# A graph attention loop: the four query products of a quad in a row on TensorE, and the score one step earlier on VectorE

## The chip, the cores and the metric

One core of one Trainium2 chip runs the whole program. The metric is the device time of one launch in microseconds (us). A core has five engines that run side by side, each through its own list of instructions in order: TensorE (PE in the profile, PEld for its weight loads), VectorE (DVE), ScalarE (ACT), GpSimd (POOL) and SyncE (SP). They meet only at semaphores.

## The reference, cut to what matters

The program is a network of four pairs of a graph layer and a feed-forward layer over 6250 nodes and 100000 edges. The change lies in the first graph layer, an attention over edges with four heads of 64 channels:

```python
q = (h @ Wq + bq).reshape(N, H, C)          # N 6250, H 4, C 64
k = (h @ Wk + bk).reshape(N, H, C)
v = (h @ Wv + bv).reshape(N, H, C)
score = jnp.einsum('ehc,ehc->eh', q[dst], k[src]) / np.sqrt(C)
m = jax.ops.segment_max(score, dst, num_segments=N)
ex = jnp.exp(score - m[dst])
denom = jax.ops.segment_sum(ex, dst, num_segments=N)
agg = jax.ops.segment_sum((ex / denom[dst])[:, :, None] * v[src], dst, num_segments=N)
```

## The kernel before

`edge_attend` runs over the edges, sorted by the block of 128 nodes that they point to, in tiles of 128 edges. Four tiles are a quad, and there are 208 quads (832 tiles). Four quads are a group, over which the running maximum of a node is brought up to date. A step of the loop works on many quads at once, each at another stage; the number ahead of each stage in the lists handed to `steps` is its lag, that is how many steps after the quad's first it is done. All engines run the loop unrolled, each with its own list.

The stages of a quad q, by engine:

- POOL, `gather` (line 2715): four indirect transfers bring value and key rows of 128 edges each. It waits for the score of quad q-2, as there are two lanes.
- VectorE, `onehot` (line 2878), step q: a 0/1 matrix that tells which node each edge points to.
- TensorE, `turn_s` (line 2781), step q+1: four transposes of it. ScalarE, `copy_st` (line 2726), step q+2: copies them out of the accumulator memory. There is one such buffer, so the copy waits until the products of quad q-1 are done, and `turn_s` of quad q+1 waits for this copy.
- TensorE, `query` (line 2790), step q+2: for each tile a 128x128 by 128x256 product that spreads the queries of the nodes to the edges.
- VectorE, `score` (multiply in line 2888, reduce in line 2891), step q+4: waits for the gather and for all four products.
- Once in four steps, for the whole group: `flip` (lines 2803 and 2805, TensorE, lag 4) turns the scores, ScalarE's `spread` (line 2741) takes them on; `within`, `across` and `under` (VectorE, lags 5 to 7) scan for the maxima, with small products `meet`, `reach_back` and `lower` (line 2829, lag 7) of TensorE between them; ScalarE's `expo` (lines 2749 and 2751) makes the weights.
- ScalarE, `widen` (line 2757) and `weigh` (line 2766, sixteen scalings, and line 2767), step q+10.
- TensorE, `collect` (line 2838), step q+11: one product a tile, into one of two accumulator buffers (`BK` is 2). Tile t waits until tile t-2 has been added.
- VectorE, `add` (line 2971, and the fade in line 2960 once a group), step q+12: adds each tile's product to its block of nodes.

The order within a step comes from `steps`. It calls every stage's function in the order of the list. One without a `yield` is done at once; one with a `yield` is a generator, of which nothing is done yet. Then the generators take turns, a piece each up to its next `yield`:

```python
turns = [fn(s - lag, (slot - lag) % unroll) for lag, fn in stages if not peeled or 0 <= s - lag < n]
turns = [t for t in turns if t is not None]
while turns:
    turns = [t for t in turns if next(t, turns) is not turns]
```

On TensorE `collect` and `query` are generators, and the other stages are plain. So a step of TensorE before is: `turn_s`, then what there is of `flip`, `meet`, `reach_back` and `lower`, then tiles 0 and 1 of `collect`, two products of `query`, tile 2, the other two products, tile 3. On VectorE `onehot` is plain and comes first; then the multiply, the first add, the first piece of `within`, `across` or `under`, then the reduce, the second add, a piece, the third add, a piece, the fourth add. In the step with the fade, the fade takes the place of the first add and the four adds move back by one turn.

Of the kernel before, what the change touches and what calls it, by code (L numbers as in the profile page):

```python
# [71 lines left out]
def steps(eng, n, stages, lead=4, tail=0, unroll=2, in_order=False):  # L72

    total = n + max(lag for lag, _ in stages)
    if not in_order:  # L80
        stages = sorted(stages, key=lambda s: -s[0])

    def emit(s, slot, peeled):
# [5 lines that stand above are left out]
    rounds = max(0, (n - lead - tail) // unroll)  # L89
    for s in range(min(lead, total)):  # L90
        emit(s, s % unroll, True)
    if rounds:
        with eng.Fori(0, rounds) as i:
            for k in range(unroll):
                emit(i * unroll + (lead + k), (lead + k) % unroll, False)
    for s in range(lead + unroll * rounds, total):
        emit(s, s % unroll, True)
# [1705 lines left out]
def blocks_of(nc, engine, L, q, tiles=Q):  # L1803

    _, vals = nc.values_load_multi_w_load_instructions(L.block[0:1, ds(q * tiles, tiles)], engines=(engine,),
                                                       min_val=0, max_val=T - 1,
                                                       skip_runtime_bounds_check_because="made below T on chip")
    return vals
# [841 lines left out]
def edge_attend(nc, core, L, name, table, queries, acc, scale):  # L2650

    H, W, n, CQ, U, BK = 4, D, L.quads, 4, 14, 2
# [5 lines left out]
    with Phase(nc, name) as ph:  # L2658
        ring = ph.sb("ring", [P, LANE_SETS * Q, LANE])

        def rows(q, a, b):
            at, lane = q // LANE_SETS % LANE_SLOTS * LANE_STEP, q % LANE_SETS * Q
            return ring[:, lane:lane + Q, at + a:at + b]
# [35 lines left out]
        whole = dict(unroll=U, lead=n + 16, in_order=True)  # L2699
# [4 lines left out]
        with nc.Block() as block:  # L2704
            @block.gpsimd
            def _(pool):
                def gather(q, slot):
                    if q >= LANE_SETS:
                        pool.wait_ge(val_ready, q - LANE_SETS + 1)
                    if q >= AWAY:  # L2710
                        pool.wait_ge(out_done, (q - AWAY + 1) * Q)
                    pool.sem_inc(taken, 1)
                    for j in range(Q):
                        t = q * Q + j
                        pool.indirect_dma_start(rows(q, 0, 2 * D)[:, j, :], None, table,  # L2715
                                                bass.IndirectOffsetOnAxis(ap=L.src[:, t:t + 1], axis=0)
                                                ).then_inc(got[q % LANE_SETS], 16)
                steps(pool, n, [(0, gather)], **whole)
# [51 lines left out]
            @block.tensor  # L2770
            def _(pe):
                for k in range(2):
                    pe.matmul(o[0:1, k, 0:half], core.ident[:, P - 1:P], L.dst[:, k * half:(k + 1) * half],
                              start=True, stop=True).then_inc(lasts, 1)

                def turn_s(q, slot):
                    pe.wait_ge(s_ready, q + 1)
                    if q:
                        pe.wait_ge(st_ready, q)
                    for j in range(Q):  # L2780
                        ins = pe.transpose(stp[:, j, :], s4[:, slot, j, :], core.ident_b[:])
                    ins.then_inc(st_turned, 1)

                def query(q, slot):
                    b = blocks_of(nc, mybir.EngineType.PE, L, q)
                    pe.wait_ge(st_ready, q + 1)
                    if q >= 2:
                        pe.wait_ge(prod_own, q - 1)
                    for j in range(Q):
                        ins = pe.matmul(qe[:, q % 2, j, :], st[:, j, :],  # L2790
                                        queries[:, ds(b[j], 1), :].rearrange("p o d -> p (o d)"), start=True, stop=True)
                        if j == 1:
                            yield
                    ins.then_inc(q_done, 1)

                def flip(q, slot):
                    if closes(q):
                        c = q // CQ
                        pe.wait_ge(val_ready, q + 1)
                        if c:  # L2800
                            pe.wait_ge(scanned, c * PER)
                            pe.wait_ge(weight_ready, c)
                        pe.transpose(score_t, val[:, c % 2].rearrange("p h t -> p (h t)"), core.ident[:])
                        pe.wait_ge(copied, c + 1)
                        pe.transpose(dst_t, dst4[:].rearrange("p h t -> p (h t)"), core.ident[:]).then_inc(flipped, 1)

                def meet(q, slot):
                    if closes(q):
                        c = q // CQ
                        pe.wait_ge(scanned, c * PER + 3)  # L2810
                        if c:
                            pe.wait_ge(fade_ready, c)
                        pe.matmul(ends_p[:, :, :, 0], behind[:, 0:1], core.ident[0:RW, 0:RW], start=True, stop=True)
                        pe.matmul(ends_p[:, :, :, 1], ahead[:, P - 1:P], core.ident[0:RW, 0:RW], start=True, stop=True
                                  ).then_inc(met, 1)

                def reach_back(q, slot):
                    if closes(q):
                        c = q // CQ
                        pe.wait_ge(scanned, c * PER + 11)  # L2820
                        for k in range(2):
                            pe.matmul(reach_p[:, k:k + 1], az[:, k, :], core.ones[0:1, 0:1], start=True, stop=True)
                        pe.matmul(fade_p, first[:], drop, start=True, stop=True).then_inc(reached, 1)

                def lower(q, slot):
                    if closes(q):
                        c = q // CQ
                        pe.wait_ge(scanned, (c + 1) * PER)
                        pe.transpose(wp, far[:], core.ident[0:RW, 0:RW]).then_inc(lowered, 1)

                def collect(q, slot):
                    pe.wait_ge(wide_ready, q + 1)
                    pe.wait_ge(weighed, q + 1)
                    for j in range(Q):
                        t = q * Q + j
                        if t >= BK:
                            pe.wait_ge(acc_own, t - BK + 1)
                        pe.matmul(o[:, t % BK, 0:W + H], sf[:, q % 2, j, :], rows(q, 0, W + H)[:, j, :], start=True, stop=True  # L2838
                                  ).then_inc(out_done, 1)
                        if j:  # L2840
                            yield
                steps(pe, n, [(11, collect), (1, turn_s), (2, query), (4, flip), (5, meet), (6, reach_back), (7, lower)], **whole)

            @block.vector
            def _(dve):
# [106 lines left out]
                def add(q, slot):  # L2952
# [12 lines left out]
                    for j in range(Q):  # L2965
# [4 lines left out]
                        a = acc[:, ds(b[j], 1), :]  # L2970
                        dve.tensor_tensor(a, a, o[:, t % BK, 0:W + H].unsqueeze(1), ALU.add).then_inc(acc_own, 1)  # L2971
                        yield
                steps(dve, n, [(4, score), (12, add), (0, onehot), (5, within), (6, across), (7, under)], **whole)

def finish_gnn(nc, core, name, acc, heads, table=None, select=False, beside=None, park=None):
# [1587 lines left out]
```

## Time and profile before

| | |
|---|---|
| median of 3 runs | 9275.9 us (9260.68 to 9276.66) |
| the profiled execution | 9267.7 us, its span 9265.7 us |
| busy share of the span | PE 67%, DVE 66%, POOL 57%, PEld 50%, ACT 34% |
| line 2888, multiply of the score | x208, 1214 ns each |
| line 2891, reduce of the score | x208, 1204 ns each |
| line 2971, add of a tile | x832, 410 ns each |
| line 2790, a half of a query product | x1664, 402 ns each |
| line 2766, a scaling | x3328, 336 ns each |

A product of this type is two MATMUL instructions, so a quad's `query` is eight. In a timeline, instructions of one line that follow on each other are merged: "x4" in a row of line 2790 is two products, "x2" in one of line 2838 is one tile, "x4" of line 2781 is one `turn_s`.
### The profile page before, as it was taken

What the parts mean: (1) busy time and instruction counts of PE and PEld (TensorE: products, weight loads), DVE (VectorE), ACT (ScalarE), POOL (GpSimd) and SP (SyncE); (2) the same over time, 40 slices, a digit from 0 to 9 for tenths busy, and PEclk for the clock granted to TensorE, in tenths of its full rate; (3) what the DMA queues carried; (4) which work ended last, traced back from release to release, by engine and by line L of the source; (5) the groups of instructions that cost most, each with busy time, mean ns of one, the idle gap of its engine ahead of it and who ended that gap; (6) DMA issues with size and microseconds to landing.
All of it is one profiled execution on the core that took longest, in us unless ns stands there. A gap on an engine that the chain in (4) does not pass through costs nothing. (4 is left out here: it accounts for less than half of the span.)

```text
span 9265.7 us, 130668 instructions
## 1 busy us (share of the span) xinstructions
PE 6217.1 (67%) x32165; PEld 4651.1 (50%) x32299; DVE 6129.7 (66%) x16852; ACT 3193.7 (34%) x9297; POOL 5314.8 (57%) x5294
## 2 busy tenths in 40 slices
PE   1366777872398655555788888298567776484399
PEld 0133555552377343444566666276445554373387
DVE  8787888886574766654788888411667776635544
ACT  0123888884322200002233333322244443412322
POOL 0362666664655577773777777466377773442422
PEclk9688999995599877775777777599788887596599
DMA  9413656662265333331111111166533334374365
GB/s 294 143 51 104 174 168 175 173 169 76 90 209 177 119 102 101 100 101 34 9 9 9 9 9 9 56 214 189 180 105 104 104 103 98 129 235 108 102 197 165
DMA packets 685777, 1089.77 MB, mean 118 GB/s; under 512 B 139599, under 2 KB 473511, under 8 KB 684892
## 3 DMA queue, kind: packets, MB, share of 16 engines
q0 software_dynamic: 248352, 553.07, 22.3%
q1 hardware_dynamic: 411052, 476.40, 16.6%
q10 hardware_dynamic: 25744, 53.10, 2.0%
q8 instruction: 250, 4.10, 0.2%
q14 instruction: 379, 3.10, 0.1%
HBM read 864.19 MB, written 226.64 MB: 118 GB/s over the span
## 5 line engine op out<-in xcount | busy, mean ns | idle before, releaser
L4064 POOL DMA_INDIRECT gat_edges_rows<-gat_table,gat_room x1080 | 1081.8, 1002 | 329.3 <-issue 324.2
L2715 POOL DMA_INDIRECT l_edges_ring<-pairs,first_room x832 | 841.5, 1011 | 597.6 <-issue 241.7
L1799 POOL DMA_INDIRECT l_sum_rows<-l_feats,l_sum_ix x832 | 827.2, 994 | 327.0 <-issue 222.4
L2226 PE MATMUL l_sum_o<-l_sum_rows,l_sum_s 128*128 128x256 f32 x1664 | 610.8, 528 | 455.1 <-DVE l_sum_s L2269 216.8
L2766 ACT ACTIVATE l_edges_ring<-l_edges_ring,l_edges_weight 128x64 f32<-128x64 f32 x3328 | 816.4, 336 | 0.0
L3867 ACT ACTIVATE m_ffn_ht<-m_ffn_hp,m_ffn_b1t 128x256 f32<-128x256 f32 x800 | 378.6, 473 | 1178.2 <-PE m_ffn_hp L3835 1177.1
L4231 DVE TENSOR_REDUCE gat_edges_top<-gat_edges_mx 128x4 f32<-128x512 f32 x1080 | 733.9, 683 | 74.6 <-PE gat_edges_mx L4135 71.6
L3845 PE MATMUL m_ffn_yp<-m_ffn_w2b,m_ffn_ht 128*128 128x256 f32 x3200 | 740.1, 384 | 44.2 <-ACT m_ffn_ht L3867 42.9
L3835 PE MATMUL m_ffn_hp<-m_ffn_xt,m_ffn_w1b 128*128 128x256 f32 x3200 | 739.8, 385 | 6.4 <-DVE m_ffn_xt L3882 2.9
L2226 PEld LDWEIGHTS l_sum_o<-l_sum_rows,l_sum_s 128*128 128x128 f32 x1664 | 412.5, 262 | 646.9 <-DVE l_sum_s L2269 320.0
L3845 PEld LDWEIGHTS m_ffn_yp<-m_ffn_w2b,m_ffn_ht 128*128 128x128 f32 x3200 | 592.2, 190 | 155.6 <-ACT m_ffn_ht L3867 44.5
L3835 PEld LDWEIGHTS m_ffn_hp<-m_ffn_xt,m_ffn_w1b 128*128 128x128 f32 x3200 | 607.5, 192 | 107.5 <-ACT m_ffn_ht L3867 15.9
L2838 PE MATMUL l_edges_o<-l_edges_ring,l_edges_sf 128*128 128x260 f32 x1664 | 535.2, 427 | 150.3 <-DVE l_acc L2971 142.7
L2313 DVE TENSOR_TENSOR l_acc<-l_acc,l_sum_o 128x256 f32 x832 | 349.8, 420 | 356.2 <-PE l_sum_o L2226 268.0
L3798 POOL DMA_INDIRECT m_by_node<-m_ffn_ys,m_ffn_home x328 | 327.6, 999 | 421.4 <-issue 328.1
L4135 PE MATMUL gat_edges_mx<-gat_edges_pt,gat_edges_sel 128*128 128x128 bf16 x4320 | 528.9, 259 | 25.2 <-issue 12.0
L4132 PE MATMUL gat_edges_mx<-ident_b,gat_edges_far 128*128 128x512 bf16 x946 | 447.1, 473 | 140.0 <-DVE gat_edges_top L4231 133.3
L4135 PEld LDWEIGHTS gat_edges_mx<-gat_edges_pt,gat_edges_sel 128*128 128x128 bf16 x4320 | 408.1, 116 | 199.2 <-issue 125.8
L4167 PE MATMUL gat_edges_sums<-gat_edges_weighted,gat_edges_sf 128*128 128x20 f32 x2160 | 474.2, 304 | 46.9 <-DVE gat_edges_weighted L4300 41.6
L2393 POOL DMA_INDIRECT x_all<-l_feats,main_room x432 | 423.9, 981 | 131.6 <-issue 125.5
L4167 PEld LDWEIGHTS gat_edges_sums<-gat_edges_weighted,gat_edges_sf 128*128 128x128 f32 x2160 | 433.2, 252 | 66.7 <-issue 65.9
L3882 DVE COPY m_ffn_xt<-m_ffn_xtp 128x512 f32<-128x512 f32 x196 | 135.3, 690 | 498.4 <-PE m_ffn_xtp L3822 496.1
(863 smaller groups left out, 15579.0 us busy)
## 6 DMA issues: line engine op xcount, KB each, us to landing
m_ffn_w1b<-in_L_ffn_W SPq DMA_DIRECT2D x108, 512.0 KB, 4.5
m_ffn_w2b<-in_L_ffn_W SPq DMA_DIRECT2D x108, 512.0 KB
sorted_rows<-count_main_zero ACTq DMA_DIRECT2D x1, 51858.0 KB
m_ffn_xs<-sorted_rows SPq DMA_DIRECT2D x196, 258.0 KB, 3.3
m_ffn_w1b<-in_L_ffn_w SPq DMA_DIRECT2D x32, 1024.0 KB, 6.1
m_ffn_w2b<-in_L_ffn_w SPq DMA_DIRECT2D x32, 1024.0 KB, 5.5
l_proj_taken<-m_by_node SPq DMA_DIRECT2D x42, 768.0 KB, 7.0
m_ffn_b2b<-in_L_ffn_b SPq DMA_DIRECT2D x196, 128.0 KB, 3.2
```

What stands on the lines that cost most here:

```text
L1799: pool.indirect_dma_start(rows[:, j, :], None, table, bass.IndirectOffsetOnAxis(ap=ix[:, j:j + 1], axis=0)).then_inc(sem, 16)
L2226: ins = pe.matmul(o[:, j, 0:R], s4[:, slot % G4 if H else slot, j, :], rhs, start=True, stop=True)
L2715: pool.indirect_dma_start(rows(q, 0, 2 * D)[:, j, :], None, table, bass.IndirectOffsetOnAxis(ap=L.src[:, t:t + 1], axis=0)).then_inc(got[q ...
L2766: act.activation(v, v, ACT.Identity, scale=p[:, h, t0 + j:t0 + j + 1])
L2838: pe.matmul(o[:, t % BK, 0:W + H], sf[:, q % 2, j, :], rows(q, 0, W + H)[:, j, :], start=True, stop=True).then_inc(out_done, 1)
L3835: ins = pe.matmul(hp[:, k % HB, 0:S2], w1b[:, par, c, k * P:(k + 1) * P], xt[:, par, c, :], start=(c == 0), stop=(c == DC - 1))
L3845: ins = pe.matmul(yp[:, par, h, :], ht[:, par, k, h * P:(h + 1) * P], w2b[:, par, k, :], start=(k == 0), stop=(k == HC - 1))
L4064: pool.indirect_dma_start(rows[:, q % RR, j, :], None, table, bass.IndirectOffsetOnAxis(ap=L.src[:, t:t + 1], axis=0)).then_inc(got[q % GS ...
L4132: pe.matmul(out, far[:, q % 2, j, :], core.ident4_b[:].rearrange("p h k -> p (h k)"), start=True, stop=False, skip_group_check=True)
L4135: ins = pe.matmul(out[:, h * P:(h + 1) * P], sel[:, j * H + h, :], pt[:, q % 2, :], start=False, stop=(h == H - 1), skip_group_check=True)
L4167: pe.matmul(sums[:, ds(b[j], 1), :].rearrange("p o r -> p (o r)"), sf[:, q % RW, j, :], wr[:, q % RW, j, :], start=False, stop=True, skip_ ...
L4231: dve.tensor_reduce(top[:, t % RT, :], mx[:, t % BK, :].rearrange("p (h k) -> p h k", h=H), AX.X, ALU.max).then_inc(top_own, 1)
```

## The change

`query` loses its `yield`, and VectorE's `score` has a lag of three instead of four.

```diff
@@ def query(q, slot):
                     for j in range(Q):
                         ins = pe.matmul(qe[:, q % 2, j, :], st[:, j, :],
                                         queries[:, ds(b[j], 1), :].rearrange("p o d -> p (o d)"), start=True, stop=True)
-                        if j == 1:
-                            yield
                     ins.then_inc(q_done, 1)
@@ the list of VectorE
-                steps(dve, n, [(4, score), (12, add), (0, onehot), (5, within), (6, across), (7, under)], **whole)
+                steps(dve, n, [(3, score), (12, add), (0, onehot), (5, within), (6, across), (7, under)], **whole)
```

The list of TensorE stays as it is: `[(11, collect), (1, turn_s), (2, query), (4, flip), (5, meet), (6, reach_back), (7, lower)]`. Without a `yield`, `query` is a plain function there.

## Rows read from the trace of the kernel before

**Rows 1.** Line 2960, once a group: count, least/median/most ns, first and last start.

```profile
L2960 DVE TENSOR_TENSOR l_acc<-l_acc,l_edges_minor x52: 416/418/476, 881.5 to 2123.5; 128x256 f32 x52
```

**Rows 2.** Windows: length, PE, PEld, DVE, ACT, POOL busy, clock, DMA share, GB/s.

```profile
1000.00:2000.00 1000.00, 790.38 (x3782) 572.67 (x3782) 860.96 (x1875) 844.23 (x3258) 661.75 (x654) 0.96 0.61 172
...
4000.00:5000.00 1000.00, 708.95 (x4649) 537.39 (x4704) 688.95 (x2169) 246.41 (x533) 670.39 (x663) 0.73 0.16 30
```

**Rows 3.** Waits within 805 to 2141 us: total us, times, longest.

```profile
ACT l_edges_st L2726 <- PE l_edges_qe L2790: 130.6, 98, 5.6
...
DVE l_acc L2971 <- PE l_edges_o L2838: 108.9, 169, 2.1
...
DVE l_edges_ring L2888 <- PE l_edges_qe L2790: 5.7, 2, 3.6
```

**Rows 4.** Timeline of TensorE, 1400 to 1440 us: start, us, what.

```profile
1410.25 1.91 PE L2790 MATMUL l_edges_qe<-x_all,l_edges_st 128*128 x4
...
1414.43 0.38 PE L2781 MATMUL l_edges_stp<-ident_b,l_edges_s 128*128 128x128 bf16 x4 [0.38 <-ACT l_edges_st L2726]
1414.87 0.27 PE L2829 MATMUL l_edges_turned<-ident,l_edges_far 64*128 64x64 f32 x1
...
1416.93 0.71 PE L2838 MATMUL l_edges_o<-l_edges_ring,l_edges_sf 128*128 128x260 f32 x2
1417.47 1.03 PE L2790 MATMUL l_edges_qe<-x_all,l_edges_st 128*128 x4
1418.39 0.70 PE L2838 MATMUL l_edges_o<-l_edges_ring,l_edges_sf 128*128 128x260 f32 x2
1420.46 0.38 PE L2781 MATMUL l_edges_stp<-ident_b,l_edges_s 128*128 128x128 bf16 x4 [1.36 <-ACT l_edges_st L2726]
...
1420.79 0.27 PE L2805 MATMUL l_edges_turned<-ident,l_edges_dst 128*64 128x128 f32 x1
...
1426.58 0.38 PE L2781 MATMUL l_edges_stp<-ident_b,l_edges_s 128*128 128x128 bf16 x4 [0.76 <-ACT l_edges_st L2726]
...
1436.88 0.38 PE L2781 MATMUL l_edges_stp<-ident_b,l_edges_s 128*128 128x128 bf16 x4 [0.38 <-ACT l_edges_st L2726]
```

**Rows 5.** Timeline of VectorE, 1400 to 1440 us.

```profile
1415.34 1.20 DVE L2888 TENSOR_TENSOR l_edges_ring<-l_edges_ring,l_edges_qe 128x1024 f32<-128x1024 f32 x1
...
1417.93 0.40 DVE L2971 TENSOR_TENSOR l_acc<-l_acc,l_edges_o 128x260 f32 x1
...
1419.24 0.42 DVE L2971 TENSOR_TENSOR l_acc<-l_acc,l_edges_o 128x260 f32 x1 [0.27 <-PE l_edges_o L2838]
1419.58 0.68 DVE L2878 TENSOR_TENSOR l_edges_s<-row,first_room 128x512 bf16<-128x512 f32 x1
1420.47 1.22 DVE L2888 TENSOR_TENSOR l_edges_ring<-l_edges_ring,l_edges_qe 128x1024 f32<-128x1024 f32 x1 [0.21 <-DMA l_edges_ring<-pairs,first_room]
...
1424.01 0.39 DVE L2971 TENSOR_TENSOR l_acc<-l_acc,l_edges_o 128x260 f32 x1
...
1426.91 1.22 DVE L2888 TENSOR_TENSOR l_edges_ring<-l_edges_ring,l_edges_qe 128x1024 f32<-128x1024 f32 x1
...
1429.93 0.40 DVE L2971 TENSOR_TENSOR l_acc<-l_acc,l_edges_o 128x260 f32 x1
...
1432.60 1.20 DVE L2888 TENSOR_TENSOR l_edges_ring<-l_edges_ring,l_edges_qe 128x1024 f32<-128x1024 f32 x1
...
1435.33 0.40 DVE L2971 TENSOR_TENSOR l_acc<-l_acc,l_edges_o 128x260 f32 x1
```

**Rows 6.** Timeline of ScalarE, 1400 to 1440 us.

```profile
1415.18 0.22 ACT L2751 ACTIVATE l_edges_weight<-l_edges_turned 128x64 f32<-128x64 f32 x1 [0.79 <-PE l_edges_turned L2829]
...
1419.74 0.57 ACT L2726 CAST l_edges_st<-l_edges_stp 128x512 f32<-128x512 bf16 x1
...
1421.10 0.27 ACT L2741 ACTIVATE l_edges_far<-l_edges_turned 64x128 f32<-64x128 f32 x1 [0.78 <-PE l_edges_turned L2805]
...
1425.86 0.57 ACT L2726 CAST l_edges_st<-l_edges_stp 128x512 f32<-128x512 bf16 x1
```

## The prediction

> **What bounds the kernel now.** The page puts no single engine ahead over the whole span, so the change must be read from its own stage. I first looked for the loop's period. Line 2960 is executed once in four quads: 52 times, the first at 881.5 us and the last at 2123.5 us [rows 1]. That makes (2123.5 - 881.5)/51 = 24.35 us for a group of four steps, 6.09 us a step, and this is the number to beat. Next comes the busy time by stage: from 1000 to 2000 us VectorE is 861 us busy of 1000, ScalarE 844, TensorE 790, with the clock granted at 0.96 (first row of [rows 2]). So three engines are close together, and a step is set by who waits for whom. The waits in the loop name two that the change aims at: ScalarE's copy of the turned one-hot waits 130.6 us for the query products, and VectorE's adds wait 108.9 us for the collected tile. VectorE's score waits for the query products only 5.7 us in all [rows 3]: at a lag of four the products are nearly always there.
>
> Then the timelines, engine by engine, of one group of four steps. I call the steps by what VectorE does in them besides score, add and one-hot: A (fade and `within`), B (`across`), C (`under`), D (nothing). On TensorE, P is the start of `turn_s`: 1414.43 in C, 1420.46 in D, 1426.58 in A, and 1436.88 in the next C [rows 4]. That undisturbed group takes 22.45 us, against the mean of 24.35: some 1.9 us a group are disturbances (late gathers, stretches of slow clock).
>
> **The change part by part.** No instruction is added or removed, and no transfer. What moves is an order.
>
> *On TensorE.* `query` loses its only yield, so it is no longer a generator. `steps` runs plain functions while it makes the list, in the order of the list, and generators only after that. `query` therefore goes from between the collected tiles to right behind `turn_s`, ahead of `flip`, `meet`, `reach_back` and `lower`, and ahead of the four collected tiles, which now stand in a row too. Removed is the pair of products between tile 2 and tile 3: in D tile 2 starts at 1416.93, the products at 1417.47, tile 3 at 1418.39 [rows 4].
>
> *On VectorE.* The score of a quad comes one step earlier. The products of quad q stand in TensorE's step q+2, and VectorE now scores in step q+3. TensorE's step cannot begin before tile 3 of the step before, and tile 3 waits for the accumulator of tile 1, that is for VectorE's second add (two accumulator buffers). So this ring closes within one step: second add, tile 3, `turn_s`, four query products, multiply, add, reduce, second add. In the kernel before there is a whole step of slack in it. I price it:
>
> - second add's end to tile 3: 0.06 us (1417.93 + 0.40 = 1418.33, tile 3 at 1418.39) [rows 4, 5].
> - tile 3 to what follows on TensorE: 0.54 us (1416.93 to 1417.47, the same tile shape ahead of the products). It stands nowhere unhindered ahead of `turn_s`, which always waits for ScalarE there now.
> - `turn_s` to the first product: not in the trace. The nearest rows are the second `flip` at 0.33 us behind `turn_s` (1420.46 to 1420.79) and `lower` at 0.44 us (1414.43 to 1414.87) [rows 4]. I take 0.44, since the products also need register loads and their own weights; ends are 0.33 and 0.75 us (0.75 is when ScalarE starts behind `lower`, 1415.18 [rows 6]).
> - four products in a row: two take 1.03 us and the next work starts 0.92 us after their start, so 0.92 + 1.03 = 1.95 us.
> - to the multiply, another 0.06 us as above.
>
> From the end of a second add to the multiply: 0.06 + 0.54 + 0.44 + 1.95 + 0.06 = 3.05 us. VectorE without that wait is at the multiply after 2.14 us in the kernel before (1418.33 to 1420.47, of which 0.21 us is a late gather) [rows 5]. From the multiply to the second add's end, by step [rows 5]: D 1418.33 - 1415.34 = 2.99, A 1424.40 - 1420.47 = 3.93, B 1430.33 - 1426.91 = 3.42, C 1435.73 - 1432.60 = 3.13. The ring is 6.04 (D), 6.98 (A), 6.47 (B) and 6.18 (C), 25.67 us a group.
>
> *On ScalarE.* Its wait for the query products goes, because they are now early. But `flip` and `lower` now stand behind four products, and ScalarE's `spread` (line 2741) and `expo` (line 2751) wait for them at the head of its step. Behind each stand `widen`, sixteen scalings and the next copy, and for that copy waits the next `turn_s`. Before: `lower` step from 1414.43 to 1420.46 = 6.03 us, of which ScalarE's work runs without a gap from 1415.18 to the copy's end at 1420.31; `flip` step from 1420.46 to 1426.58 = 6.12 us, ScalarE from 1421.10 to 1426.43 [rows 4, 6]. ScalarE already sets these two. The change puts two times 0.92 us of products ahead of the wait, of which a little was hidden (`lower` also waited for VectorE); I take 1.8 us. That makes 7.83 us and 7.92 us. Both are above the ring's 6.04 and 6.98, so in D and A ScalarE sets the step, and in A's and C's successors the ring does.
>
> Sum: 7.83 + 7.92 + 6.47 + 6.18 = 28.40 us a group. The old disturbances are not simply added: POOL's gathers get more time a step, so late ones hide behind the new wait. A slow clock does not hide, since the products are now on the path. Two products took 1.91 us at 1.2 GHz (1410.25) against 1.03 at 2.4 GHz [rows 4], so four cost 1.76 us more. A granted clock of 0.96 is the slow level in 8% of the time: 4 x 0.08 x 1.76 = 0.56 us a group if the clock stays as it is. 28.96 - 24.35 = 4.61 us, times 52 groups = 240 us. The gathers' cycle (a score frees the lane for the quad after next) has the same two steps as before, so an earlier score by itself buys nothing there.
>
> The profiled execution took 9267.7 us (span 9265.7), within the three runs of before and 8 us under their median, 9275.9. 9267.7 + 240 = 9508 us. With 0.33 and 0.75 us for the open term the two ring steps and the two ScalarE steps all move: 4 x -0.11 and 4 x +0.31 us, -23 and +64 us, so 9485 to 9572.
>
> **The rivals.**
>
> *Only the ring binds* (ScalarE finds slack that I don't see, as when `flip` and `lower` cost it less than the products ahead of them): 25.67 - 24.35 = 1.32, times 52 = +69 us, 9337. For it: the shift of 1.8 us is inferred. Against it: ScalarE's rows have no gap behind line 2741 or 2751.
>
> *The clock falls.* The gaps in TensorE's work grow in D and A. From 4000 to 5000 us, in another loop with TensorE 71% busy, the granted clock is 0.73 (second row of [rows 2]): slow for 54% of the time. With that here: 4 x 0.54 x 1.76 = 3.8 us, 28.40 + 3.8 - 24.35 = 7.85, times 52 = +408 us, 9676. Against it: 0.96 in this loop at 79%. The Trainium skill says in "TensorE: Matmul & The Clock Gate", section "A second HAM failure mode: psum-queue depth-cycling", that a TensorE which idles often between groups of matmuls swings between its two clocks. The second row of [rows 2] agrees with it.
>
> *Faster: VectorE's wait at the adds goes and nothing takes its place.* Tile 3 then follows tile 2 at once, and the 108.9 us of [rows 3] go: 9267.7 - 109 = 9159. It decides where the four products end before VectorE's one-hot does, that is within (1419.58 + 0.68) - 1418.33 = 1.93 us of the second add [rows 5] and not 3.0; that needs a `turn_s` which does not wait for tile 3. The ring speaks against it, as TensorE runs in order. The Trainium skill, "Perfetto Trace Analysis", section "Identifying the Most-Contended Engine", would judge TensorE's headroom by the busy share of its weight loads and look to the most occupied engine first. Here that is 57% for the loads and 86% for VectorE, so by that rule this rival is the likely one; the ring is a matter of order and not of occupancy.
>
> *No change*: the ring's 25.67 or less with all 1.9 us of disturbances swallowed, so that about 24.35 remains, 9268.
>
> **How the numbers follow.** Ring and ScalarE 0.60, ring alone 0.12, falling clock 0.11, faster 0.11, no change 0.06. The predicted time is the first case's, 9508 us; its own range is 9440 to 9575. The range of 8 in 10 takes in the ring alone and the falling clock: 9325 to 9690. Faster by over 0.2% (19 us, about what this kernel's runs can tell): 0.11; within it 0.06; slower 0.83.
>
> **What would show it.** In the profile after: line 2960's 52 executions lie 28 to 30 us apart; VectorE's line 2888 waits for the query products (L2790) some 200 us or more instead of 5.7; ScalarE's line 2726 hardly waits for them; lines 2741 and 2751 wait about 2.4 us each time instead of 0.8; the adds wait less for tile 3. The prediction is wrong if the multiply does not wait, or if lines 2741 and 2751 start as soon after `turn_s` as now.

## The result and the profile after

| | median | runs | ratio to before |
|---|---|---|---|
| before | 9274.34 us | 9260.68 to 9293.37 | |
| after | 9674.62 us | 9650.89 to 9678.64 | 1.0427 (1.0416 to 1.0439) |

The change costs 400 us, 4.3%. It was forecast slower, at 9508 us with a range to 9690; the direction and the range held, the size did not: 240 us were forecast.

The whole loss lies in the loop. Two lines fell out of the file, so the fade of line 2960 [rows 1] and its neighbours have numbers smaller by two on VectorE; the fade that [rows 1] counts is line 2958 after.

```profile
L2958 DVE TENSOR_TENSOR l_acc<-l_acc,l_edges_minor x52: 416/418/426, 889.5 to 2525.3; 128x256 f32 x52
```

(2525.3 - 889.5)/51 = 32.07 us a group, against 24.35. The 7.72 us between them make 402 us in 52 groups, which is the loss. The window of the loop's middle, to be read beside the first row of [rows 2], shows every engine less busy and the clock at 0.85 instead of 0.96:

```profile
1000.00:2000.00 1000.00, 735.00 (x2865) 481.63 (x2865) 659.95 (x1421) 636.01 (x2464) 493.67 (x495) 0.85 0.46 130
```

The waits of the loop, within 805 to 2541 us, beside [rows 3] (us in total, times, longest):

```profile
DVE l_edges_ring L2886 <- PE l_edges_qe L2790: 463.3, 153, 5.5
...
ACT l_edges_far L2741 <- PE l_edges_turned L2803: 230.8, 51, 5.9
...
ACT l_edges_weight L2751 <- PE l_edges_turned L2827: 168.1, 51, 4.2
...
DVE l_acc L2969 <- PE l_edges_o L2836: 56.1, 148, 2.1
...
ACT l_edges_st L2726 <- PE l_edges_qe L2790: 37.0, 33, 7.8
```

What the change aimed at did shrink: the adds wait 56 us instead of 109, the copy 37 instead of 131. In its place VectorE's multiply waits 463 us for the products (5.7 before), and ScalarE waits 399 us at lines 2741 and 2751 (89 before).

One group on TensorE, to be read beside [rows 4]; `turn_s` (L2781) begins each step:

```profile
1377.16 0.38 PE L2781 MATMUL l_edges_stp<-ident_b,l_edges_s 128*128 128x128 bf16 x4 [0.94 <-ACT l_edges_st L2726]
1377.78 3.60 PE L2790 MATMUL l_edges_qe<-x_all,l_edges_st 128*128 x8 [0.24 <-issue]
...
1385.49 0.39 PE L2781 MATMUL l_edges_stp<-ident_b,l_edges_s 128*128 128x128 bf16 x4
1385.72 1.95 PE L2790 MATMUL l_edges_qe<-x_all,l_edges_st 128*128 x8
...
1391.68 0.39 PE L2781 MATMUL l_edges_stp<-ident_b,l_edges_s 128*128 128x128 bf16 x4
...
1399.37 0.58 PE L2781 MATMUL l_edges_stp<-ident_b,l_edges_s 128*128 128x128 bf16 x4 [1.65 <-ACT l_edges_st L2726]
1399.99 3.77 PE L2790 MATMUL l_edges_qe<-x_all,l_edges_st 128*128 x8
...
1409.72 0.59 PE L2781 MATMUL l_edges_stp<-ident_b,l_edges_s 128*128 128x128 bf16 x4 [1.09 <-ACT l_edges_st L2726]
1410.33 3.77 PE L2790 MATMUL l_edges_qe<-x_all,l_edges_st 128*128 x8
```

| stretch | forecast | here | row of four products |
|---|---|---|---|
| 1377.16 to 1385.49 (ring, VectorE in B) | 6.47 | 8.33 | 3.60, slow clock |
| 1385.49 to 1391.68 (ring, VectorE in C) | 6.18 | 6.19 | 1.95 |
| 1391.68 to 1399.37 (`lower`, ScalarE) | 7.83 | 7.69 | 1.95 |
| 1399.37 to 1409.72 (`flip`, ScalarE) | 7.92 | 10.35 | 3.77, slow clock |

The two steps at full clock came out within 0.15 us. The two others are longer by 1.86 and 2.43 us, and in both the row of products took 1.65 to 1.82 us more than 1.95. Each of the two slow rows follows a wait of TensorE for ScalarE's copy (0.94 us at 1377.16, 1.65 us at 1399.37).

The group shown is typical. From 1000 to 2000 us the row of the `flip` step took over 3 us in 26 of 31 groups and the row of the step behind it in 30 of 30; of the 62 rows of the other two steps it was one. So the question for the experiments: is the clock the cause of the missing 160 us or a sign of it, and do the parts of the order cost what they were priced at?

### The profile page after: what moved, and what is told of

Read it like the earlier page. It is cut to its first block and busy times, and to the rows that moved or that the text cites. A ratio compares the mean times of both kernels' runs of the same rounds, so it can differ in the third digit from the quotient of the medians.

```text
span 9672.0 us, 130668 instructions
## 1 busy us (share of the span) xinstructions
PE 6427.7 (66%) x32165; PEld 4717.6 (49%) x32299; DVE 6145.6 (64%) x16852; ACT 3190.9 (33%) x9297; POOL 5313.6 (55%) x5294
## 5 line engine op out<-in xcount | busy, mean ns | idle before, releaser
L2836 PE MATMUL l_edges_o<-l_edges_ring,l_edges_sf 128*128 128x260 f32 x1664 | 558.2, 443 | 300.8 <-DVE l_acc L2969 293.2
L2886 DVE TENSOR_TENSOR l_edges_ring<-l_edges_ring,l_edges_qe 128x1024 f32<-128x1024 f32 x208 | 254.0, 1221 | 522.5 <-PE l_edges_qe L2790 463.3
L2790 PE MATMUL l_edges_qe<-x_all,l_edges_st 128*128 x1664 | 572.6, 504 | 17.0 <-issue 11.0
L2836 PEld LDWEIGHTS l_edges_o<-l_edges_ring,l_edges_sf 128*128 128x128 f32 x1664 | 288.3, 204 | 504.7 <-DVE l_acc L2969 463.5
```

Of the source, the lines that this page charges most:

```text
L2790: ins = pe.matmul(qe[:, q % 2, j, :], st[:, j, :], queries[:, ds(b[j], 1), :].rearrange("p o d -> p (o d)"), start=True, stop=True)
```

## Experiments

The period is worked out as above, from the first and last of the 52 fades of the one profiled execution; the clock is that of 1000 to 2000 us. A ratio is against the kernel before on the same chip. The medians come from several chips, on which the kernel before takes 9266 to 9289 us, so differences between runs are taken from the periods here (52 groups each).

| kernel | median us | ratio to before | us a group | clock |
|---|---|---|---|---|
| before | 9274.34 | | 24.35 | 0.96 |
| after | 9674.62 | 1.0427 (1.0416 to 1.0439) | 32.07 | 0.85 |
| row ahead, lag 4 | 9626.74 | 1.0388 (1.0372 to 1.0404) | 31.66 | 0.86 |
| row between tiles, lag 3 | 10074.97 | 1.0874 (1.0857 to 1.0890) | 39.92 | 0.76 |
| row between tiles, lag 4 | 9255.41 | 0.9989 (0.9980 to 0.9998) | 23.93 | 0.96 |
| after, `flip` and `lower` first | 9501.82 | 1.0253 (1.0238 to 1.0269) | 28.90 | 0.91 |
| after, idle products (10) | 9548.72 | 1.0285 (1.0267 to 1.0303) | 29.79 | 0.95 |
| after, idle products (10 and 20) | 9503.83 | 1.0235 (1.0217 to 1.0252) | 28.63 | 1.00 |
| row ahead, lag 4, idle products (10) | 9484.01 | 1.0215 (1.0197 to 1.0233) | 28.67 | 1.00 |
| row between, lag 4, idle products (10) | 9260.28 | 0.9973 (0.9963 to 0.9983) | 24.00 | 0.99 |
| `flip` and `lower` first, idle products (20) | 9430.92 | 1.0152 (1.0135 to 1.0169) | 27.08 | 0.98 |

### Row ahead of everything, the score back at four

```diff
 after:
-                steps(dve, n, [(3, score), (12, add), (0, onehot), ...
+                steps(dve, n, [(4, score), (12, add), (0, onehot), ...
```

> Products in a row ahead of flip, lower and the tiles, as in the change; the score back at a lag of four, so the ring within one step is open. Theory 1 (two losses: the ring through the score, and ScalarE's late flip and lower, made larger by a slower clock): the multiply no longer waits for the products, but lines 2741 and 2751 still do about 2.4 us each time; D and A stay near 7.8 and 7.9 us, B and C fall to 5.9 or less, about 27.5 us a group, 9440 to 9540 us. Theory 2 (the earlier score is the whole loss): 9250 to 9290 us, as before. Theory 3 (the place of the products is the whole loss, the lag is nothing): 9650 to 9690 us, as after.

31.66 us a group, 9627 us. Theory 1 is off by about 90 us, and theory 2 is out: with the old lag almost the whole loss remains. Theory 3 comes nearest, 23 us off: the old lag gives back 0.41 us a group. The multiply is indeed free, but now the first add waits for tile 0, which stands behind the row (the run with idle products below shows it without the slow clock).

### Row between tiles 1 and 2, the score at three

```diff
 before:
                     for j in range(Q):
                         ins = pe.matmul(qe[:, q % 2, j, :], st[:, j, :], ...
-                        if j == 1:
-                            yield
                     ins.then_inc(q_done, 1)
+                    yield
...
-                steps(dve, n, [(4, score), ...
+                steps(dve, n, [(3, score), ...
```

> The score at a lag of three, but the four products in a row between tiles 1 and 2, behind flip and lower. ScalarE is served as early as in the kernel before; the ring is closed, and longer than in the change by two tiles (0.9 us). Theory 1: lines 2741 and 2751 wait about 0.8 us as before, the multiply waits in every step, about 29 us a group, 9510 to 9620 us. Theory 2: slower than before as well, near the kernel after. Theory 3: 9250 to 9290 us, since nothing stands ahead of flip and lower.

39.92 us a group: far above what any theory said. In this place the lag decides everything, since the same order at four gives 23.93. VectorE's timeline of one step (second add, the multiply that follows) and TensorE's work between:

```profile
1431.81 0.40 DVE L2970 TENSOR_TENSOR l_acc<-l_acc,l_edges_o 128x260 f32 x1
...
1440.63 1.22 DVE L2887 TENSOR_TENSOR l_edges_ring<-l_edges_ring,l_edges_qe 128x1024 f32<-128x1024 f32 x1 [6.09 <-PE l_edges_qe L2790]
```
```profile
1432.81 0.39 PE L2781 MATMUL l_edges_stp<-ident_b,l_edges_s 128*128 128x128 bf16 x4
1434.00 0.56 PE L2821 MATMUL l_edges_turned<-ones,l_edges_cuts 1*64 1x1 f32 x4 [0.80 <-DVE l_edges_first L2928]
...
1435.01 2.10 PE L2837 MATMUL l_edges_o<-l_edges_ring,l_edges_sf 128*128 128x260 f32 x4
1436.90 3.62 PE L2790 MATMUL l_edges_qe<-x_all,l_edges_st 128*128 x8
```

From second add to multiply it is 8.4 us, where the change was priced at 3.05. I had added two tiles (0.9 us) to the ring, but `reach_back` (line 2821) also stands ahead of the products here and waits for the end of VectorE's step (2.2 us from `turn_s` to the tiles at 1435.01), and the clock is slow: two tiles 2.10 us, the row 3.62. No run parts the clock's share of the 39.92 from the order's. Nor was ScalarE served as early as expected: lines 2741 and 2751 wait 4.4 and 3.3 us each time, not 0.8.

### Row between tiles 1 and 2, the score at four

The first half of the edit above, without the second.

> Both undone in their effect, the row kept: four products in a row between tiles 1 and 2, lag four. No ring, ScalarE early, and no products between tiles 2 and 3. Theory 1: no loss; the adds wait less for tile 3 and the copy of line 2726 less for the products, 9210 to 9265 us. Theory 3 in the form that a row of four is bad wherever it stands: slower than before by more than 50 us.

23.93 us a group, ratio 0.9989: about 10 us faster than before by the medians, with an interval that ends just under 1, and the only order here that beats it. (The period comes from the fastest of the eleven executions.) A row of four is not bad in itself; its place is.

### The change, with flip and lower ahead of the row

```diff
 after:
-                steps(pe, n, [(11, collect), (1, turn_s), (2, query), (4, flip), (5, meet), (6, reach_back), (7, lower)], **whole)
+                steps(pe, n, [(11, collect), (1, turn_s), (4, flip), (7, lower), (2, query), (5, meet), (6, reach_back)], **whole)
```

> The change, but flip and lower stand ahead of the four products in TensorE's list, so ScalarE is served as early as before; the ring stays, in C's successor longer by the wait of lower for VectorE. Theory 1: lines 2741 and 2751 wait about 0.8 us; about 27 us a group and some clock on top, 9410 to 9520 us, so 150 to 260 us under the kernel after. Theory 2 (the ring, by the earlier score, is the whole loss): as after or above, 9660 to 9720 us. Theory 3 (ScalarE's late flip and lower are the whole loss): 9250 to 9300 us.

28.90 us a group, 9502 us: theory 1's range. By the periods it is 165 us faster than the kernel after. Lines 2741 and 2751 still wait 2.3 us each time and not 0.8 as expected, but `turn_s` hardly waits for ScalarE any more (7 us in the whole loop, 131 in the kernel after): ScalarE no longer sets a step, and waits because TensorE comes late. The clock rises to 0.91 with it, so this run alone does not part ScalarE's share from the clock's.

### Idle products to keep the clock

Ten products of the one-hot with the identity, ahead of `turn_s` in two steps of four. They fill the wait for ScalarE, and their result is overwritten unread.

```diff
 after:
+                def warm(q, slot, count):
+                    pe.wait_ge(prod_own, q - 2)
+                    for k in range(count):
+                        pe.matmul(qe[:, (q - 1) % 2, 0, :], core.ident_b[:],
+                                  s4[:, slot].rearrange("p j k -> p (j k)")[:, 0:W], start=True, stop=True)
                 def turn_s(q, slot):
                     pe.wait_ge(s_ready, q + 1)
+                    if q >= 4 and q % CQ >= 2:
+                        warm(q, slot, 10)
```

> The kernel after, with ten idle products (their result is overwritten unread) ahead of turn_s in the two steps of a group in which TensorE waits there for ScalarE. Theory 1a (the steps in D and A are as long as they are because the clock falls in that wait, and then the row of four takes 3.6 to 3.8 us instead of 1.95): the row takes 1.95 us in all steps, a group is 28.4 to 29.3 us, 9480 to 9530 us. Theory 1b (the order costs all of it, the clock is an effect and not a cause): 9660 to 9700 us, 32 us a group.

29.79 us a group, 9549 us: 19 us above theory 1a's range and over 110 us under 1b's. More work on TensorE, and 2.28 us a group less. The second run adds twenty more, between tiles 1 and 2 in the step of the fade:

```diff
+                        if j == 2 and q % CQ == 0 and q + 9 < n:
+                            pe.wait_ge(prod_own, q + 9)
+                            for k in range(20):
+                                pe.matmul(qe[:, q % 2, k % Q, 0:P], core.ident_b[:], core.ident_b[:], start=True, stop=True)
```

> As the run before, with twenty small idle products more between tiles 1 and 2 in the step of the fade, the other long gap of TensorE. Theory 1a: the clock stays at 0.97 or more, about 28.4 us a group, 9470 to 9500 us; where the first ten were not enough, the gain comes here. Theory 1b: as after, 9660 to 9700 us.

The clock stands at 1.00, a group takes 28.63 us, and the order alone had been priced at 28.40; the median of 9504 lies 4 us above theory 1a's range. TensorE in the two steps that were slow (lines shifted; 2779 are idle products, 2789 is `turn_s`, 2798 the row):

```profile
1401.20 1.25 PE L2779 MATMUL l_edges_qe<-l_edges_s,ident_b 128*128 128x256 bf16 x10
1402.94 0.40 PE L2789 MATMUL l_edges_stp<-ident_b,l_edges_s 128*128 128x128 bf16 x4 [0.48 <-ACT l_edges_st L2726]
1403.55 1.99 PE L2798 MATMUL l_edges_qe<-x_all,l_edges_st 128*128 x8 [0.21 <-issue]
...
1411.26 0.39 PE L2789 MATMUL l_edges_stp<-ident_b,l_edges_s 128*128 128x128 bf16 x4
1411.79 1.99 PE L2798 MATMUL l_edges_qe<-x_all,l_edges_st 128*128 x8
...
1417.89 0.39 PE L2789 MATMUL l_edges_stp<-ident_b,l_edges_s 128*128 128x128 bf16 x4
```

The rows take 1.99 us, the steps 8.32 us (7.92 forecast, 10.35 after) and 6.63 us (6.47, 8.33 after). Theory 1a holds: the clock is a cause, worth 32.07 - 28.63 = 3.44 us a group net of what the idle products themselves cost, and not only a sign of idle time.

### The same at a lag of four

The idle products of the first kind, in the kernel with the row ahead and the score at four.

> Row ahead of flip and lower, score at a lag of four, and the ten idle products. With the clock kept, what is left over the kernel before is ScalarE's late flip and lower alone, and the difference to the run with the score at three is the ring alone. Theory 1: 7.8 and 7.9 us for the two steps that wait for ScalarE, about 5.9 for the two others, 27.5 us a group: 9430 to 9460 us, 30 to 60 us under the same with a lag of three. If the ring is nothing: the same time as with a lag of three.

28.67 us a group against 28.63 with the score at three: with the clock kept, the earlier score costs the loop nothing where the row stands ahead of the tiles. (The medians are 20 us apart, 9484 and 9504; 4 us of that lie up to the last fade, 2344.2 and 2348.5 us, and where the rest comes from is not shown.) The expected 27.5 was wrong, and VectorE's rows say why (2894 multiply, 2977 add):

```profile
1409.35 1.22 DVE L2894 TENSOR_TENSOR l_edges_ring<-l_edges_ring,l_edges_qe 128x1024 f32<-128x1024 f32 x1
1413.90 0.43 DVE L2977 TENSOR_TENSOR l_acc<-l_acc,l_edges_o 128x260 f32 x1 [3.33 <-PE l_edges_o L2844]
```

The multiply does not wait, the first add does, 3.33 us: tile 0 stands behind the same row. The ring closes through the tile instead of the score.

### The between-tiles order with idle products

> Four products in a row between tiles 1 and 2, lag four, with the ten idle products. The clock is 0.96 there without them, slow for some 8% of the time. If the clock's falls cost time in this order too: 10 to 40 us under the same without idle products, 9215 to 9245 us. If the idle products themselves get in the way: above it, up to 9290 us.

24.00 us a group against 23.93 without them, so nothing gained in the loop, though the clock goes from 0.96 to 0.99. The steps did change. From 1000 to 2000 us the two steps behind `flip` are shorter on average (5.37 to 4.68 us and 5.63 to 5.32), and the `lower` and `flip` steps, which end with the idle products, are longer (6.76 to 7.16 and 6.36 to 6.84). That fits both cases expected at once, a gain by the clock and a price of the idle products, but no run takes the two apart. The ratio of 0.9973 is lower than the 0.9989 without idle products, but was taken on another chip, and the intervals touch; I read no difference into it.

### Flip and lower ahead of the row, the clock kept

The fourth kernel with the twenty idle products at the fade.

> The change with flip and lower ahead of the products, and twenty small idle products between tiles 1 and 2 in the step of the fade, where this order still had its slow stretches. With the clock kept, the difference to the change's own order with the clock kept (28.63 us a group) is what ScalarE's late flip and lower cost alone. If ScalarE's wait sets two steps of the group: 27.0 to 27.6 us a group, 9400 to 9440 us. If the ring through the products sets them anyway: 28.3 us a group or more, 9470 us or more.

27.08 us a group, 9431 us, as expected for the case that ScalarE's wait sets two steps. Against 28.63 for the change's own order with the clock kept, this order saves 1.55 us a group. Nearly all of it is in the `flip` step (8.32 to 7.18 us on average from 1000 to 2000 us). The `lower` step gains 0.1 us (7.74 to 7.64, with 5 of its 36 rows still slow), as `lower`, now ahead of the row, makes the row wait for VectorE too (0.69 us at 1424.17). So 1.55 us is what the reordering saves, and not the whole price of ScalarE's wait. As `turn_s` waits for ScalarE only 7 us in the whole loop, the ring now sets all four steps as far as the waits show.

## Why the prediction was right in direction and short in size

- **The row moves ahead of `flip`, `lower` and the tiles, and ScalarE waits for it.** Right, and near in size: 7.83 us forecast for the `lower` step, 7.69 measured; 7.92 for the `flip` step, 8.32 with the clock kept; 28.40 us forecast for the whole group before the clock, 28.63 measured with the clock kept. Serving the two first saves 1.55 us a group (28.63 - 27.08), 81 us in 52 groups.
- **The ring within one step.** Its length was right (6.19 us against 6.18), in part by luck: the products followed `turn_s` after 0.23 us (1385.49 to 1385.72), under the 0.33 to 0.75 given for that term, and VectorE took 3.32 us from the multiply to the second add's end instead of 3.13. (The steps that the ring sets in the sum are B and C; "in A's and C's successors" misnames them. And `turn_s` did not always wait for ScalarE before, but in 162 of 208 steps; the 0.54 us taken from tile 3 to it came out, 1384.95 to 1385.49.) Its cause was half wrong. The prediction laid it on the score's lag of three. The runs at a lag of four show a ring of the same length through tile 0 and the first add (28.67 against 28.63 with the clock kept, 31.66 against 32.07 without), so the earlier score adds little or nothing to it. It is the place of the row, between tile 3 of one step and tile 0 of the next, where the kernel before has no products, that puts four of them into a ring. What is left when `flip` and `lower` are served first and the clock is kept at 0.98 is 27.08 - 24.35 = 2.73 us a group, 142 us. The ring alone had been forecast at 25.67; that run's is longer by the waits of `lower` ahead of the row. The lag decides much only where the row stands late, as in the order between tiles: 39.92 us a group at three, 23.93 at four.
- **The clock: the step that failed.** The sum took "0.56 us a group if the clock stays as it is". It did not stay. It fell to 0.85, and cost 3.44 us a group, 179 us, where 0.56 us had been put down, 29 us. The falling clock stood as a rival with a chance of 0.11 and 408 us, with a clock of 0.73. The time came out within 2 us of that rival's 9676, but by luck: the clock fell less far, and the price per slow share was too low, two errors that cancel. At 0.85 the clock is slow 30% of the time, which by the prediction's formula gives 4 x 0.30 x 1.76 = 2.1 us. The slow time is not spread evenly over the step. It lies on the rows of the same two steps in nearly every group, and mostly in full: 3.77 - 1.95 and 3.60 - 1.95 make 3.47 us, against 3.44 measured by the idle products.
- **The rule on the clock.** The Trainium skill says in "TensorE: Matmul & The Clock Gate", section "A second HAM failure mode: psum-queue depth-cycling", that a TensorE idling often between groups of matmuls swings between its clocks. The runs with idle products agree: 0.85 without them, 0.95 with the waits ahead of `turn_s` filled, 1.00 with the gap at the fade filled too. It deserved more than 0.11: the prediction itself had lengthened those gaps.
- **The faster rival.** The adds' wait fell by 53 us (109 to 56), and the time still rose; what was freed at the adds came back almost nine times over at the multiply (458 us more). The busy shares did not tell this, the order did.
- **Disturbances.** That late gathers would hide behind the new waits is in line with the sum, but was not tested by itself. VectorE's multiply still waits 53.9 us for them (46 times; 76.1 us, 78 times before), so they hide in part.
- **The signs.** The multiply's 463 us (200 or more forecast), line 2726's 37 us and the adds' 56 us came as forecast. The period did not (28 to 30 us forecast, 32.07 measured), nor did lines 2741 and 2751, which wait 4.5 and 3.3 us each time instead of 2.4. With the clock kept they are 28.63, 3.1 and 3.2 us, so the slow clock explains the period and most of the excess at line 2741.

So 402 us by the loop's periods split into 179 (clock, shown by the idle products), 81 (saved by serving ScalarE first) and a rest of 142. That the rest is the products in the ring is argued from the waits and from the order between tiles, which has no such loss; no run measures it alone.

## What to carry to other kernels

In a loop of several in-order engines, look for rings that close within one step before moving anything: work put between two waits of such a ring lengthens the ring by its full duration, however idle its engine is, and the step by what goes beyond the ring's slack. Serve first, on an engine with slack, the short instructions that another busy engine waits for, unless they wait themselves: here that won 1.1 us at `flip` and 0.1 at `lower`. Put long rows where the engine would wait anyway, and leave their reader a step of slack: the same four products cost 10 us less than before between tiles 1 and 2 with the score at four, some 400 us more ahead of tile 0, and some 800 us more between tiles 1 and 2 with the score at three. When a change makes TensorE wait more in the loop, price a falling clock too, with the next rows slow in full: here it was 179 of 402 us.

## What the runs showed of the hardware

Forty idle products a group (ten in each of two steps, and twenty at the fade) made the loop of the kernel after 3.44 us a group faster (32.07 to 28.63) by filling waits of TensorE. In the group shown the clock falls around TensorE's wait of 1.65 us at 1399.37, and two rows of products are slow before it is back: 3.77 us at 1399.99 and again at 1410.33. The same wait does not always do it: in the group before, a wait of 1.66 us at 1368.82 left the next row at 1.99 us, and the row after that was the slow one. In the order with the row between tiles 1 and 2 and the score at four, ten idle products in each of two steps raised the clock from 0.96 to 0.99 and left the period as it was (23.93 and 24.00 us): two of the four steps became shorter, and the two that end with the idle products longer.
